# Row maxima and row sums of the attention folded across partitions on VectorE instead of by TensorE transposes, with the instruction order of every engine drawn up anew

## What was changed

The first copy of the running sum is dropped: the first addition reads two exponentiated tiles. For the maxima of all groups, and the sums of all but the last, the TensorE transposes go. In their place VectorE transposes the 128x512 tile in blocks of 32x32, reduces each block row to one value (128x16), then combines the four quadrants of 32 partitions: it copies partitions across (two copies of 64 partitions, then four of 32) and combines, twice. A last block transpose with a broadcast input spreads the result, the maxima into the PSUM bank, the inverse sums straight into SBUF. The last group's sums are still transposed by TensorE. Every engine's instruction list is ordered anew: among other things, TensorE now has the keys, the query and the first scores of group g + 1 behind the scores of group g, and `x_normalised`, the splits of weights and the evictions stand at other places.

```diff
@@ -132,6 +134,11 @@
     oT = [sb("oT_hi", [P, QW], F32R), sb("oT_lo", [P, QW], F32R)]
     rmax_at = -(-top[0] // 32) * 32
     rmax = sb("running_max", [P, QW])
+    flip = sb("block_transposed", [P, QW])
+    quad = sb("quadrant_row", [P, NB])
+    swap = sb("swapped_row", [P, NB])
+    pairs2 = sb("row_of_two", [P, NB])
+    full = sb("row_of_four", [P, NB])
     mrow = sb("row_max", [P, GQ])
     csum = sb("column_sum", [P, QW])
     rsum = sb("row_sum", [P, GQ])
...
@@ -200,12 +207,13 @@
     q_mm, q_cp, qx_mm = sem("q_multiplied"), sem("q_copied"), sem("q_transposed")
     q_b, q_hi_s, q_split = sem("q_with_bias"), sem("q_hi_ready"), sem("q_split")
     s_mm, s_ev, mx_s = sem("scores_multiplied"), sem("scores_copied"), sem("running_max_step")
-    mt_mm, mr_s, mb_mm = sem("max_transposed"), sem("row_max_ready"), sem("max_spread")
+    fold_s, mb_s = sem("fold_step"), sem("max_of_columns_ready")
     sub_s, ex_s = sem("max_subtracted"), sem("exp_ready")
     p_hi_s, p_lo_s, sm_s = sem("p_hi_ready"), sem("p_split"), sem("running_sum_step")
     pv_mm = sem("pv_multiplied")
...
                 act.wait_ge(p_lo_s, KT * (g - 1) + kt + 1)
-                act.wait_ge(sm_s, KT * (g - 1) + kt + 1)
+                act.wait_ge(sm_s, (KT - 1) * (g - 1) + max(kt, 1))
             elif kt == KT - 1:
                 act.wait_ge(pad, 5)
             act.activation(sT[0:n, kt, :], bank(kt % S_RING)[0:n, :], ACT.Copy).then_inc(s_ev, 1)
@@ -482,8 +492,8 @@
             act.activation(oT[0][:, :], pv_bank(g), ACT.Identity, bias=bv[:, g:g + 1]).then_inc(o_hi_s, 1)
 
         def inverse_rows(g):
-            act.wait_ge(rb_mm, g + 1)
-            need(act, on_s, g)
+            act.wait_ge(rb_mm, 1)
+            act.wait_ge(on_s, g)
             act.activation(rrow[:, :], sum_bank(g), ACT.Copy).then_inc(rc_s, 1)
 
...
@@ -761,15 +771,78 @@
                 so_far = rmax[0:n, :]
             dve.tensor_tensor(rmax[0:n, :], bank(kt % S_RING)[0:n, :], so_far, ALU.max).then_inc(mx_s, 1)
 
-        def row_max(g):
-            dve.wait_ge(mt_mm, g + 1)
-            dve.tensor_reduce(mrow[:, :], bank(B_M).rearrange("p (h n) -> p h n", h=GQ), AX.X, ALU.max)\
-               .then_inc(mr_s, 1)
+        fold = [0]
+
+        def fold_step(ins):
+            fold[0] += 1
+            ins.then_inc(fold_s, 1)
+
+        def folded():
+            dve.wait_ge(fold_s, fold[0])
+
+        def max_flip(g):
+            dve.wait_ge(mx_s, (KT - 1) * (g + 1))
+            fold_step(dve.transpose(flip[:, :], rmax[:, :]))
+
+        def sum_flip(g):
+            dve.wait_ge(sm_s, (KT - 1) * (g + 1))
+            fold_step(dve.transpose(flip[:, :], csum[:, :]))
+
+        def quadrant(op):
+            folded()
+            fold_step(dve.tensor_reduce(quad[:, :], flip[:, :].rearrange("p (b j) -> p b j", j=BLK), AX.X, op))
+
+        def halves(op):
+            folded()
+            dve.tensor_copy(swap[0:64, :], quad[64:128, :])
+            fold_step(dve.tensor_copy(swap[64:128, :], quad[0:64, :]))
+            folded()
+            fold_step(dve.tensor_tensor(pairs2[:, :], quad[:, :], swap[:, :], op))
+
+        def quarters(op):
+            folded()
+            for at, of in ((0, 32), (32, 0), (64, 96)):
+                dve.tensor_copy(swap[at:at + 32, :], pairs2[of:of + 32, :])
+            fold_step(dve.tensor_copy(swap[96:128, :], pairs2[64:96, :]))
+            folded()
+            fold_step(dve.tensor_tensor(full[:, :], pairs2[:, :], swap[:, :], op))
+
+        def max_quadrant(g):
+            quadrant(ALU.max)
+
+        def max_halves(g):
+            halves(ALU.max)
+
+        def max_quarters(g):
+            quarters(ALU.max)
+
+        def max_spread(g):
+            folded()
+            dve.transpose(bank(B_M).rearrange("p (b j) -> p b j", j=BLK),
+                          full[:, :].unsqueeze(2).to_broadcast([P, NB, BLK])).then_inc(mb_s, 1)
+
+        def sum_quadrant(g):
+            quadrant(ALU.add)
+
+        def sum_halves(g):
+            halves(ALU.add)
+
+        def sum_quarters(g):
+            quarters(ALU.add)
+
+        def inverse(g):
+            folded()
+            fold_step(dve.reciprocal(full[:, :], full[:, :]))
+
+        def inverse_spread(g):
+            folded()
+            dve.transpose(rrow[:, :].rearrange("p (b j) -> p b j", j=BLK),
+                          full[:, :].unsqueeze(2).to_broadcast([P, NB, BLK])).then_inc(inv_s, 1)
 
         def subtract_max(g, b):
             n = keys_in(STEPS[b][0])
             if b == 0:
-                dve.wait_ge(mb_mm, g + 1)
+                dve.wait_ge(mb_s, g + 1)
             part = sT[0:n, step_slots(b), :]
             dve.tensor_tensor(part, part, bank(B_M)[0:n, :].unsqueeze(1)
                               .to_broadcast([n, len(STEPS[b]), QW]), ALU.subtract).then_inc(sub_s, 1)
@@ -777,30 +850,31 @@
         def running_sum(g, kt):
 
             dve.wait_ge(ex_s, len(STEPS) * g + step_of(kt) + 1)
-            if kt == 0:
+            so_far = sT[:, 0, :]
+            if kt == 1:
                 if g < KVH - 1:
                     need(dve, o_add, g)
                 else:
                     dve.wait_ge(v_split, VU * KVH // 2)
-                dve.tensor_copy(sum_bank(g), sT[:, 0, :]).then_inc(sm_s, 1)
-                return
-            dve.wait_ge(sm_s, KT * g + kt)
-            if kt == KT - 1:
-                need(dve, rs_mm, g)
-            dve.tensor_tensor(sum_bank(g) if kt < KT - 1 else csum[:, :], sum_bank(g), sT[:, kt, :], ALU.add)\
+            else:
+                dve.wait_ge(sm_s, (KT - 1) * g + kt - 1)
+                so_far = sum_bank(g)
+            dve.tensor_tensor(sum_bank(g) if kt < KT - 1 else csum[:, :], so_far, sT[:, kt, :], ALU.add)\
                .then_inc(sm_s, 1)
 
         def row_inverse(g):
-            dve.wait_ge(rs_mm, g + 1)
-            need(dve, rb_mm, g)
+            dve.wait_ge(rs_mm, 1)
             dve.tensor_reduce(rsum[:, :], sum_bank(g).rearrange("p (h n) -> p h n", h=GQ), AX.X, ALU.add)\
                .then_inc(rsum_s, 1)
-            dve.wait_ge(rsum_s, g + 1)
+            dve.wait_ge(rsum_s, 1)
             dve.reciprocal(rinv[:, :], rsum[:, :]).then_inc(ri_s, 1)
 
         def normalise(g):
             dve.wait_ge(pv_mm, KT * (g + 1))
-            dve.wait_ge(rc_s, g + 1)
+            if g < KVH - 1:
+                dve.wait_ge(inv_s, g + 1)
+            else:
+                dve.wait_ge(rc_s, 1)
             dve.tensor_tensor(pv_bank(g), pv_bank(g), rrow[:, :], ALU.mult).then_inc(on_s, 1)
 
         def o_lo(g):
...
+                pass
+            else:
+                running_max(g, 1)
+                running_sum(g - 1, 7)
+                running_max(g, 2)
+                subtract_max(g - 1, 7)
+                for kt in range(8, 10):
+                    running_sum(g - 1, kt)
+                for kt in range(3, 5):
+                    running_max(g, kt)
+                v_lo((g + 1) // 2 - 1, 4)
+                for kt in range(10, 12):
+                    running_sum(g - 1, kt)
+                for kt in range(5, 7):
+                    running_max(g, kt)
+                running_sum(g - 1, 12)
+                for u in range(5, 7):
+                    v_lo((g + 1) // 2 - 1, u)
+                running_max(g, 7)
+                sum_flip(g - 1)
+                running_max(g, 8)
+                sum_quadrant(g - 1)
...
-        def max_transposes(g):
-            pe.wait_ge(mx_s, (KT - 1) * (g + 1))
-            need(pe, sub_s, len(STEPS) * g)
-            transposes([(bank(B_M)[:, h * TOK:(h + 1) * TOK], rmax[:, h * TOK:(h + 1) * TOK])
-                        for h in range(GQ)], mt_mm)
-
-        def max_spread(g):
-            pe.wait_ge(mr_s, g + 1)
-            transposes([(bank(B_M)[:, h * TOK:(h + 1) * TOK], mrow[:, h:h + 1].to_broadcast([P, P]))
-                        for h in range(GQ)], mb_mm)
-
         def values(g, kt):
             if kt == 0:
                 pe.wait_ge(v_split, VU * (g // 2) + VT_EARLY // 2)
                 pe.wait_ge(q_split, min(KVH, g + 2))
-
             elif g % 2 == 0 and kt >= VT_EARLY and kt % 2 == 0:
                 pe.wait_ge(v_split, VU * (g // 2) + kt // 2 + 1)
             pe.wait_ge(p_lo_s, KT * g + kt + 1)
@@ -1217,12 +1311,12 @@
                     kt == 0, kt == KT - 1, pv_mm)
 
         def row_sums(g):
-            pe.wait_ge(sm_s, KT * (g + 1))
+            pe.wait_ge(sm_s, (KT - 1) * (g + 1))
             transposes([(sum_bank(g)[:, h * TOK:(h + 1) * TOK], csum[:, h * TOK:(h + 1) * TOK])
                         for h in range(GQ)], rs_mm)
 
         def inverse_spread(g):
-            pe.wait_ge(ri_s, g + 1)
+            pe.wait_ge(ri_s, 1)
             transposes([(sum_bank(g)[:, h * TOK:(h + 1) * TOK], rinv[:, h:h + 1].to_broadcast([P, P]))
...
+                values(g - 1, 7)
+                scores(g, 9)
+                for kt in range(8, 10):
+                    values(g - 1, kt)
```

(406 more changed lines are left out.)

386 lines of the change are left out of this document (114 added, 272 removed).

## The program it belongs to

```python
q = (layernorm(x) @ Wq + bq).reshape(B, L, 8, 4, 128)
k, v = split(ctx @ Wkv + bkv)                      # B, 1601, 8, 128 each
scores = einsum('blkgd,bmkd->bkglm', q, k) / sqrt(128)
attn = softmax(scores, axis=-1)                    # over the 1601 keys
o = einsum('bkglm,bmkd->blkgd', attn, v).reshape(B, L, 32 * 128)
x = x + tanh(g_xattn) * (o @ Wo + bo)
x = x + tanh(g_ffn) * ffn(layernorm(x))            # base layer + top-2 of 8 low-rank experts
```

## Where the time went without the edit

| | us |
|---|---|
| time, median of 3 runs (414.51 to 415.95) | 414.83 |
| span of the profiled execution, slowest core | 396.2 |
| TensorE busy (share of span) | 380.0 (96%) |
| VectorE busy | 287.3 (73%) |
| GpSimd busy | 269.2 (68%) |
| ScalarE busy | 227.7 (57%) |

### One profiled run, no edit

How to read it: one execution, slowest core, us unless ns; L and a number is a source line. 1 busy time by engine, 2 the same in 40 slices (tenths; PEclk the granted TensorE clock), 3 DMA queues, 4 the chain that set the end, 5 groups by cost and what they waited for, 6 DMA issues and landing times.

```text
span 396.2 us, 7418 instructions; the slowest of 8 cores (391.6 to 396.2 us)
## 1 busy us (share of the span) xinstructions
PE 380.0 (96%) x2145; PEld 330.6 (83%) x2145; DVE 287.3 (73%) x427; ACT 227.7 (57%) x384; POOL 269.2 (68%) x206
## 2 busy tenths in 40 slices
PE   7898999999999999999999999999999999989985
PEld 7897889977998889878998889878998889867772
DVE  1578669975697559975797559974897489989553
ACT  3264448853686428853686429852786348959400
POOL 3405616978299947978299957978389959669910
PEclk9999899999999999999999999999999999999999
DMA  7952020012400060012300061013300020250000
GB/s 187 300 199 101 28 108 19 10 55 74 153 12 2 1 213 10 19 53 90 136 18 0 0 214 28 1 55 115 124 2 1 2 106 3 77 218 2 0 2 26
DMA packets 7719, 27.38 MB, mean 69 GB/s; under 512 B 1152, under 2 KB 3200, under 8 KB 5504
## 3 DMA queue, kind: packets, MB, share of 16 engines
q1 hardware_dynamic: 7680, 26.92, 20.4%
HBM read 26.65 MB, written 0.26 MB: 68 GB/s over the span
## 4 chain that ended last, share of the span: by engine, by line
PE 80%; DVE 7%; issue 5%; ACT 3%; DMA 2%; POOL 1%; SPq 1%; DVEq 0%; ACTq 0%; POOLq 0%
PE psum L1096 26%; PE psum L1097 25%; PE psum L1098 25%; PE psum L1145 4%; DMA x_in<-in_x 2%; DVE running_max L762 1%; DVE ctx_lo L722 1%; DVE acc L821 1%; ACT scoresT L477 1%; POOL pT_lo L360 1%; DVE oT_lo L808 1%; ACT ctx_hi L439 1%; ACT pT_hi L508 1%; DVE psum L804 1%; DVE psum L790 0%
## 5 line engine op out<-in xcount | busy, mean ns | idle before, releaser
L360 POOL TENSOR_TENSOR pT_lo<-scoresT,pT_hi 128x512 fp32r<-128x512 f32 (+1 forms) x104 | 132.4, 1300 | 61.0 <-ACT pT_hi L508 60.6
L477 ACT ACTIVATE scoresT<-psum 128x512 f32<-128x512 f32 (+1 forms) x104 | 59.2, 594 | 37.8 <-PE psum L1098 31.9
L762 DVE TENSOR_TENSOR running_max<-psum,running_max 128x512 f32<-128x512 f32 (+1 forms) x88 | 60.5, 688 | 18.0 <-ACT scoresT L477 14.0
L508 ACT ACTIVATE pT_hi<-scoresT 128x512 fp32r<-128x512 f32 (+1 forms) x104 | 62.9, 628 | 17.9 <-PE psum L1098 15.8
L774 DVE TENSOR_TENSOR scoresT<-scoresT,psum 128x1024 f32<-128x1024 f32 (+1 forms) x64 | 63.7, 1012 | 7.2 <-PE psum L1145 7.2
L492 ACT ACTIVATE scoresT<-scoresT 128x1024 f32<-128x1024 f32 (+1 forms) x64 | 57.1, 895 | 16.2 <-DVE scoresT L774 16.0
L790 DVE TENSOR_TENSOR psum<-psum,scoresT 128x512 f32<-128x512 f32 x88 | 61.0, 694 | 3.5
L1096 PE MATMUL psum<-wv_hi,ctx_lo 128*128 128x256 f32 (+1 forms) x208 | 58.2, 280 | 0.0
L1097 PE MATMUL psum<-wv_lo,ctx_hi 128*128 128x256 f32 (+1 forms) x208 | 58.0, 279 | 0.0
L1098 PE MATMUL psum<-wv_hi,ctx_hi 128*128 128x256 f32 (+1 forms) x208 | 58.0, 279 | 0.0
L1096 PE MATMUL psum<-ctx_hi,wk_lo 128*128 128x402 f32 (+1 forms) x128 | 46.3, 362 | 3.9 <-DVE ctx_lo L722 3.9
(11 more groups left out here) (133 smaller groups left out, 716.0 us busy)
## 6 DMA issues: line engine op xcount, KB each, us to landing
wq_raw<-in_Wq SPq DMA_DIRECT2D x8, 1024.0 KB, 5.8
wo_raw<-in_Wo SPq DMA_DIRECT2D x7, 1024.0 KB, 5.9
wk_raw<-in_Wk SPq DMA_DIRECT2D x8, 256.0 KB, 2.6
wv_raw<-in_Wv SPq DMA_DIRECT2D x4, 512.0 KB, 3.7
ctx_raw<-in_ctxT SPq DMA_DIRECT2D x4, 402.0 KB, 11.0
last_wo_raw<-in_Wo SPq DMA_DIRECT2D x1, 1024.0 KB, 6.1
WbT<-in_WbT SPq DMA_DIRECT2D x1, 1024.0 KB, 8.5
ctx_raw<-in_ctxT SPq DMA_DIRECT2D x4, 201.0 KB, 5.3
```

Of the source, the lines that this page charges most:

```text
L360: pool.tensor_tensor(lo[0:n, :], sT[0:n, kt, :], f32(hi[0:n, :]), ALU.subtract)\
L477: act.activation(sT[0:n, kt, :], bank(kt % S_RING)[0:n, :], ACT.Copy).then_inc(s_ev, 1)
L508: act.activation(p_slot(g, kt)[0][0:n, :], sT[0:n, kt, :], ACT.Copy).then_inc(p_hi_s, 1)
L762: dve.tensor_tensor(rmax[0:n, :], bank(kt % S_RING)[0:n, :], so_far, ALU.max).then_inc(mx_s, 1)
```

## On the chip

Slower: a run takes 9.2% more time than it did.

The changed kernel took 456.67 us (451.67 to 467.16), the kernel before 415.39 (414.51 to 418.81): slower, ratio 1.092 with a 95% interval of 1.082 to 1.102. That ratio is too mild. In some executions of every kernel here some cores show a lower TensorE clock and the time is longer (the kernel before then takes 413.5 to 416.8 us instead of 396.1 to 399.1), and the first timed runs of the kernel before were by their times very probably all of that kind, so what follows leaves such runs out. Timed side by side on one chip, the kernel before took 397.2 to 397.6 us and the changed one 450.5 to 451.9: ratio 1.135 (1.132 to 1.138). These 397.5 us are the baseline of all that follows.

A forecast was written before the change was run, and what follows sets the result against it. TensorE was taken to bound the kernel from about 60 to 345 us. Terms -11.9 - 1 + 2 + 4 = -6.9 us, put at a gain of 9 us for start-up, gave 406 us, range 399 to 413.

The forecast's parts named there:

- eight small steps near 0.18 us: In each VectorE fold: eight small steps near 0.18 us, with about four waits of 0.1 us, within 4.0 us per fold.
- 92% full in the middle: Middle groups: about 6 us more VectorE work each fits 11.4 us idle in 50; only 2 us of new TensorE waits.
- The rival named: VectorE, in order and 92% full, becomes the limit; middle gains nothing, last group costs 4 us: about 419 us; slower overall 0.09.
- TensorE's saving of 11.9 us: Transposes removed from TensorE: 30 sets of four at 0.395 us by their starts, a gain of 11.9 us.
- A block transpose at the price of a reduction: In VectorE's folds: a block transpose was assumed to cost as much as a reduction of the same width.
- What the folds add to VectorE without the wait: Two folds, less both old reductions and the dropped first copy of the sum: about 6 us more for each group.
- 2 more for the start-up: Start-up: the new order may also trim it, so the summed gain of 6.9 us was put at 9 us.
- two charges for waits: New TensorE waits of 2 us in the middle; 4 us of about 5 us added VectorE work in the last group.

## Review

### Why the prediction was wrong

The prediction was 406 us, 2% faster than 414.8; the kernel took 450.6 us beside 397.5 of the one before, 13.5% slower.

**Main cause.** VectorE's small steps that fold four quadrants into one took a mean of 0.58 us instead of 0.17, because they waited for GpSimd. Of the 120 steps, each a copy with both sides in SBUF or a combine with both inputs there, 43 were long, 0.39 to 2.30 us: every one of them started while a GpSimd instruction ran and ended 0.02 to 0.03 us after it (one at 92.34 beside 92.32 us). The other 77 took 0.17 us. GpSimd is at work 60% of the span, mostly with instructions of 1.3 and 2.4 us. With only one tile moved to PSUM, the swapped row into which the copies write and from which the combines read, the kernel took 391.0 us instead of 450.6, at 0.983 (0.980 to 0.986) of the kernel before, and no step was longer than 0.18 us, although 97 of the 120 lay wholly within a GpSimd instruction. The Trainium skill has this rule ("SBUF — State Buffer", section "Who interferes with whom"): a VectorE instruction with two SBUF inputs, beside a GpSimd instruction that reads SBUF, or a copy in a mode that takes two ports, contends with GpSimd for a shared pair of ports, and the one that issues second fully blocks. The traces agree: it was always the step that started second that was long.

**The step that failed: "eight small steps near 0.18 us".** The prediction priced each small step of a fold by a reciprocal at 0.18 us. A reciprocal is no copy and has one input, and it never waited: the seven in the changed kernel took 0.24 to 0.25 us, four of them wholly within a GpSimd instruction. The 120 steps cost 69.4 us instead of the 20.9 that they take without the wait. The price was taken by width only, not by where the operands lie and who else is at work.

**How 48 us on VectorE became 60 us of time.** The prediction said that VectorE would be 92% full in the middle and cause only 2 us of TensorE waits. In the slow folds TensorE waited up to 7.2 us for results queued behind them, three times, and 6.9 us three times more. Of the 60.7 us by which the changed kernel's span exceeds that of the variant with the row in PSUM, 45.0 are TensorE not at work (65.1 beside 20.1 us), and 15.7 are the same 2025 instructions running longer (385.0 beside 369.3). For after a pause of 7.2 us the granted clock was 0.50 for 3 us, which is half speed (1.2 GHz, where full is 2.4), and matrix multiplications that had stood 0.18 us apart stood 0.33 apart; in the variant all 40 slices of the span show a granted clock of 0.9 or more. The prediction had no term for the clock.

**The rival named** was VectorE becoming the limit by its mere fill, 419 us. Its direction was right, its reason was not: the variant with the row in PSUM has VectorE busy for 83% of the span, the same share as the changed kernel, and is faster than the kernel before.

**What held.** TensorE's saving of 11.9 us, read from the distance between starts: its busy time at full clock fell from 380.0 to 369.3 us, by 10.7. A block transpose at the price of a reduction: means of 0.69 to 0.73 us beside 0.67 for 128x512. What the folds add to VectorE without the wait: 324.6 - 287.3 = 37 us, 4.7 for each group where about 6 were charged. The prediction's terms sum to a gain of 6.9 us, with 2 more for the start-up, near the 6.5 us (397.5 - 391.0) of the variant without the wait. That its two charges for waits, 2 us in the middle and 4 in the last group, were right singly no run shows, so part of that closeness may be luck.

**The new order of the instruction lists** was treated as a help of 2 us. With folds whose steps don't wait it is worth 25 us: the old order with them took 416.5 us, 5% above the kernel before. With folds that do wait the old order took 462.1 us, on another chip, 11.5 more than the new one.

**The trace of before had the warning.** Most of its wide VectorE instructions have one input in PSUM. One that didn't, a 128x512 step with its inputs in SBUF, took 2.89 us where its twin with an input in PSUM took 0.75, and ended, at 38.25, 0.56 us after the end of a GpSimd instruction that had started before it (34.75 + 2.94 = 37.69):

```profile
34.75 2.94 POOL L339 TENSOR_TENSOR wq_lo<-wq_raw,wq_hi 128x1024 fp32r<-128x1024 f32 x1
...
35.36 2.89 DVE L821 SCALAR_TENSOR_TENSOR acc<-bo_rows,tanh_gates,x_in 128x512 f32<-128x512 f32 x1
```

In the changed kernel the same instruction, at another moment, took 0.74.

### What to carry to other kernels

Before VectorE gets small steps beside a busy GpSimd, look at where each operand lies: a copy between SBUF tiles, or a step with two SBUF inputs, can cost one whole GpSimd instruction however narrow it is, and one operand in PSUM removed that here (60 us of 451). Where a group's mean is far above that of instructions of its width, ask for its minimum, median and maximum, and lay the long ones beside the other engines' timeline. When the change puts a dependent chain into an in-order engine, price what stands behind it in the list, and the clock that TensorE loses in the pause.

### What the runs showed of the hardware

- A narrow step waited, and ended 0.02 to 0.03 us after GpSimd's instruction. A copy did so even for a GpSimd instruction with a single input: of the three copies that began at 86.38 us and ended at 89.85, the last ended with `wq_hi` (88.77 + 1.05 = 89.82). Reductions and block transposes from SBUF to SBUF never waited: 660 to 689 ns and 664 to 714 ns over all folds, though 8 of the 15 reductions and 17 of the 22 such transposes started while a GpSimd instruction ran.
- VectorE writes a block transpose straight into PSUM, with a broadcast input, in 727 ns for 128x512 in float32, hardly more than into SBUF (701 ns).
- A copy or a two-input combine on 16 columns that need not wait takes 0.16 to 0.18 us on VectorE for 32, 64 or 128 partitions, whether it crosses partitions or not.
